# Four steps of the first message stage placed inside the end of the dense stage

**Trace summary.** The page is one execution under the profiler, slowest core; times in us unless marked ns, Lnnn a source line. Parts: engine busy times, 40 slices in busy tenths (PEclk is TensorE's granted clock), DMA queues, the critical chain, the costliest instruction groups (busy, mean ns, idle before and its releaser), DMA issues. The chain is left out here.

```text
span 3027.7 us, 42015 instructions
## 1 busy us (share of the span) xinstructions
PE 1860.5 (61%) x9549; PEld 1412.6 (47%) x9549; DVE 2305.8 (76%) x8951; ACT 1892.5 (63%) x5901; POOL 2116.1 (70%) x1971
## 2 busy tenths in 40 slices
PE   2768999776663566666656666743666663444453
PEld 1546676666653455444444444222666552222231
DVE  7998888676663999999999999576888874333332
ACT  1557999886662677777777777843777772222221
POOL 6775777288888777777777777775555527777777
PEclk9778999999896777888888777955887886555555
DMA  4768999566564778777777665077444433222222
GB/s 124 243 220 272 303 301 300 184 103 89 89 90 66 198 222 208 213 212 211 214 212 211 214 212 180 24 237 231 113 115 122 123 85 99 83 82 86 85 84 61
DMA packets 373302, 493.79 MB, mean 163 GB/s; under 512 B 65813, under 2 KB 194635, under 8 KB 373054
## 3 DMA queue, kind: packets, MB, share of 16 engines
q1 hardware_dynamic: 288382, 388.81, 41.5%
q0 software_dynamic: 84672, 102.29, 17.0%
HBM read 259.57 MB, written 232.90 MB: 163 GB/s over the span
## 5 line engine op out<-in xcount | busy, mean ns | idle before, releaser
L1180 POOL DMA_INDIRECT rows_ab<-state,src_row_t x392 | 395.0, 1008 | 288.5 <-ACT na_h L284 120.6
L755 POOL DMA_INDIRECT state<-rows_ab,end_t x196 | 304.9, 1555 | 113.8 <-ACT rows_ab L723 54.3
L910 PE MATMUL bank<-m1w,feat_a 128*128 128x128 f32 x1568 | 276.7, 334 | 161.0 <-DVE feat_b L819 105.2
L910 PEld LDWEIGHTS bank<-m1w,feat_a 128*128 128x128 f32 x1568 | 262.8, 248 | 226.0 <-issue 163.5
L245 DVE BATCH_NORM_STATS2 ne_stat<-rows_ab 128x6 f32<-128x128 f32 x392 | 85.2, 280 | 318.8 <-DMA rows_ab<-state,src_row_t 318.7
L937 POOL DMA_INDIRECT rows_o<-state,src_t x196 | 202.3, 1032 | 106.3 <-ACT nb_h L284 52.5
L268 ACT ACTIVATE ne_small<-ne_small,eps_col 128x4 f32<-128x4 f32 (+1 forms) x147 | 43.4, 295 | 351.4 <-DVE ne_small L263 351.4
L678 POOL DMA_INDIRECT src_row_t<-row_of,src_t x196 | 215.0, 1097 | 64.0 <-issue 64.0
L284 ACT ACTIVATE na_h<-xin,nd_small 128x128 f32<-128x128 f32 x528 | 234.8, 625 | 37.6 <-DVE nd_small L277 37.6
L594 POOL DMA_INDIRECT hidden<-e_rows,idx_t x196 | 195.8, 999 | 81.8 <-issue 59.5
L669 POOL DMA_INDIRECT row_of<-end_rows,end_t x196 | 203.2, 1037 | 59.8 <-issue 59.8
(11 more groups left out here) (242 smaller groups left out, 6631.0 us busy)
## 6 DMA issues: line engine op xcount, KB each, us to landing
state<-rows_o SPq DMA_DIRECT2D x244, 260.0 KB, 3.9
state<-xin SPq DMA_DIRECT2D x195, 256.0 KB
out_x<-feat_cd SPq DMA_DIRECT2D x195, 256.0 KB
rows_ab<-state SPq DMA_DIRECT2D x131, 260.0 KB, 4.3
xin<-in_x SPq DMA_DIRECT2D x131, 256.0 KB, 4.8
mask<-mask_line SPq DMA_DIRECT2D x196, 128.0 KB, 3.3
xin<-state SPq DMA_DIRECT2D x98, 256.0 KB, 2.7
xin<-state SPq DMA_DIRECT2D x64, 260.0 KB, 4.6
```

The source lines that it names most:

```text
L755: pool.indirect_dma_start(out=state, out_offset=index_of(end_t[:, 0, :], c, g), in_=messages[c % 4][:, g, :], in_offset=None, compute_op=A ...
L910: last = nc.tensor.matmul(banks[2 + b % 2][0:n, g * P:(g + 1) * P], feat_a[:, b % 2, g * P:g * P + n], W["m1w"][:, :], start=True, stop=True)
L1180: pool.indirect_dma_start(out=rows_ab[:, s, g, 0:width], out_offset=None, in_=source, in_offset=index_of(src_row_t[:, :], c, g), bounds_ch ...
```

**Old kernel.**

- median of 3 runs: 3023.56 us (3021.63 to 3023.91)
- profiled execution: 3029.46 us, span 3027.7 us
- mean granted TensorE clock: 0.781
- busy: PE, DVE, ACT, POOL: 61%, 76%, 63%, 70% of the span
- dense stage: up to about 578 us
- scatters of the message stage: 601 to about 966 us

**Computes.**

```python
h = jnp.maximum(_layernorm(x, axis=-1), 0.0)
x = x + _L0_gnn_ref(h, src, dst, L0_gnn_W, L0_gnn_b)

def _L0_gnn_ref(H, src, dst, W, b):
    gathered = H[dst]
    agg = jax.ops.segment_max(gathered, src, num_segments=N)
    deg = jax.ops.segment_sum(jnp.ones((src.shape[0],), jnp.float32), src, num_segments=N)
    H_neigh = jnp.where(deg[:, None] > 0, agg, 0.0)
    H_concat = jnp.concatenate([H, H_neigh], axis=1)
    return H_concat @ W.T + b
```

**Modification.** In the last step of the dense stage's loop and the three that drain it, each of the three computing engines also makes one step of the message stage (steps 0 to 3), behind its dense work of that step. The message loop then starts at step 4. The first four mask loads go out with the last dense loads' turn in SyncE's queue. All lags of the picking grow by four steps. VectorE's wait for all gathered rows moves to its first statistics, and the waits of ScalarE and TensorE for `index_made` stand behind the four steps.

```diff
-def run_steps(count, stages, slow_count=0):
+def run_steps(count, stages, slow_count=0, first=0, past=None):
-    steps = max([count + s[0] for s in stages if len(s) == 2] + [2 * (slow_count + s[1]) + s[0] for s in stages if len(s) == 3])
-    for n in range(steps):
+    steps = past or max([count + s[0] for s in stages if len(s) == 2] + [2 * (slow_count + s[1]) + s[0] for s in stages if len(s) == 3])
+    for n in range(first, steps):
...
+        HEAD = 4
+
+        def head_of(stages):
+
+            def head(t):
+                if t >= PAIRS - HEAD:
+                    run_steps(CHUNKS, stages, 0, t - PAIRS + HEAD, t - PAIRS + HEAD + 1)
+            return head
...
             index, kept = index_sync(sp), 4
+            masks = mask_load(sp, 0, scanned0, mask_in0)
...
+                if b == BLOCKS:
+                    sp.wait_ge(mask_out, 32)
+                    for c in range(4):
+                        masks(c)
...
-            sp.wait_ge(mask_out, 32)
             sp.wait_ge(columns_out, 16)
-            masks = mask_load(sp, 0, scanned0, mask_in0)
-            for c in range(4):
-                masks(c)
...
-                              (0, lambda t: nd.inverse(v, t)), (0, lambda t: nd.shift(v, t))])
+                              (0, lambda t: nd.inverse(v, t)), (0, lambda t: nd.shift(v, t)), (3, head_of(layer0_vector(v)))])
...
-                              (2, lambda t: copy(2 * t + 1)), (1, lambda t: relu(2 * t + 1))])
+                              (2, lambda t: copy(2 * t + 1)), (1, lambda t: relu(2 * t + 1)), (3, head_of(layer0_scalar(a)))])
...
-                              (2, lambda t: product(2 * t + 1)), (1, lambda t: turn(2 * t + 1))])
+                              (2, lambda t: product(2 * t + 1)), (1, lambda t: turn(2 * t + 1)),
+                              (3, head_of(layer0_tensor(p)))])
...
-            return [(1, one_hot), (0, square_off)]
+            return [(HEAD + 1, one_hot), (HEAD, square_off)]
...
-            return [(1, rows)]
+            return [(HEAD + 1, rows)]
...
-            return [(2, choose)]
+            return [(HEAD + 2, choose)]
...
-            l0_in.wait_all(v)
 
             def stats(c):
+                if c == 0:
+                    l0_in.wait_all(v)
                 ne.moments(v, c, 0, edge_row(c))
...
+            return [(0, stats), (1, lambda c: ne.inverse(v, c)), (3, maxima), (0, lambda c: ne.variance(v, c)),
+                    (1, lambda c: ne.shift(v, c)), (3, counts)] + pick_vector(v)
+
+        def layer0_vector_rest(v):
+            run_steps(CHUNKS, layer0_vector(v), 0, HEAD)
...
-            a.wait_ge(index_made, 1)
-            run_steps(CHUNKS, [(0, lambda c: ne.root(a, c)), (1, relu), (3, copy)] + pick_scalar(a))
+            return [(0, lambda c: ne.root(a, c)), (1, relu), (3, copy)] + pick_scalar(a)
...
-            layer0_scalar(a)
+            run_steps(CHUNKS, layer0_scalar(a), 0, HEAD)
...
-            layer0_tensor(p)
+            p.wait_ge(index_made, 1)
+            run_steps(CHUNKS, layer0_tensor(p), 0, HEAD)
```

More of the change, by code:

```diff
@@ L701, in counts @@
                 v.tensor_copy(messages[c % 4][:, :, P + 1], slice_of(count_t[:, 0, :], c, G)).then_inc(l0_counts.sem, 1)
-            run_steps(CHUNKS, [(0, stats), (1, lambda c: ne.inverse(v, c)), (3, maxima), (0, lambda c: ne.variance(v, c)),
-                               (1, lambda c: ne.shift(v, c)), (3, counts)] + pick_vector(v))
+            return [(0, stats), (1, lambda c: ne.inverse(v, c)), (3, maxima), (0, lambda c: ne.variance(v, c)),
+                    (1, lambda c: ne.shift(v, c)), (3, counts)] + pick_vector(v)
+        def layer0_vector_rest(v):
+            run_steps(CHUNKS, layer0_vector(v), 0, HEAD)
             wait(v, picked, CHUNKS)
@@ L744, in product @@
                 last.then_inc(l0_mm.sem, 1)
-            p.wait_ge(index_made, 1)
-            run_steps(CHUNKS, [(3, product), (2, turn)] + pick_tensor(p))
+            return [(3, product), (2, turn)] + pick_tensor(p)
         def scatter0_pool(pool, nrows):
@@ L1718, in _ @@
             v.reciprocal(norm_t[:, :], norm_t[:, :])
-            layer0_vector(v)
+            layer0_vector_rest(v)
             phase_end(v, "layer0")
```

**Effect.** New time over old: 0.9959, so close to no change.

| | before | changed |
|---|---|---|
| first comparison, median of 6 runs each | 3023.73 us | 3012.45 us (3008.88 to 3014.38) |
| ratio, 95% interval | | 0.9959 [0.9948, 0.9971] |
| profiled execution, its span | 3029.46, 3027.7 us | 3011.0, 3009.2 us |
| mean granted TensorE clock | 0.781 | 0.772 |

The change made the kernel 11.3 us faster. The forecast gain of 14.5 us lies between the two. The profiled execution before, 3029.46 us, was the longest of all of that kernel (the others took 3019.76 to 3028.05), so its span is not set against the one after; distances inside the traces are.

A forecast was written before the change was run, and what follows sets the result against it. The prediction took GpSimd's unbroken scatter row, released by the first message's copy, to bound the message stage. First scatter at about 586.5 instead of 601.0 gave 3023.6 - 14.5 = 3009.1 us; predicted 3009, range 3003 to 3016.

The forecast's parts named there:

- whatever the first scatter gains, the end of the stage gains: Message stage: 196 scatters of 1.555 us on GpSimd fill 601 to 966 us, so an earlier start moves the end equally.
- The sum: Seam of dense and message stages: delayed last dense sum plus the work behind it puts first scatter at about 586.5, 14.5 us earlier.
- One term: Dense end: one relu of 1.63 us and two roots of about 0.3 delay the last sum some 2.5 us, to about 580.7.
- The chain behind the sum: From last dense sum to first scatter: statistics 0.9, scan 1.19, relu 1.63, copy 0.6 us and a few handovers.
- The far end: End of message stage: picking now ends after the last message, but about 29 us are free before the next stage's first gather.
- The three steps more: Late picking at the message stage's end: three more steps of about 5 us still fit, both ends 14.5 us earlier.
- The loss that was named for this end: Rival: late picking needs over 12 us a step, delaying field copy and next stage; about 3031 us; slower was given 0.03.
- The mask loads: Around the dense stage's end: they fall where the DMA engines have already emptied and cost nothing visible.
- The total: Whole kernel: later stages only shift, so 3023.6 - 14.5 = 3009.1 us; faster by over 0.2% given 0.92.

The follow-up runs named there:

- second comparison: The changed kernel run again untouched beside the kernel before: 3008.76 us, median of 4 runs; ratio 0.9945 [0.9929, 0.9962].

**Why the prediction was right.**

- **The main cause: the first scatter of the message stage issues 13 to 14 us earlier, counted from the dense stage's end, chiefly because the picking no longer stands in front of the first message.** Measured from ScalarE's last dense root, the first scatter came after 33.6 us before the change and after 19.4 and 20.3 us in two traces of the changed kernel. With the picking alone moved four steps on, and nothing made inside the dense stage, it came after 22.9 us, and the kernel took 3011.5 us beside 3023.8: 10.7 of the 13.3 to 14.2 us.
- **In what way the picking stood there.** In the trace before, ScalarE finished the first message's relu at 587.40, but TensorE transposed it only at 593.17, after a picking product of 4.62 us that had itself waited 11.21 us for ScalarE; VectorE ran the scan at 596.63, after the picking's choices. ScalarE waited 3.03 us for the column loads, and with that wait taken away alone the stretch from root to scatter fell by only 2.15 us, to 31.4. A part of the price was TensorE's clock: it had idled for 11.21 us, its granted clock was 0.50, and its first picking product took 4.62 us where the next took 2.82. The Trainium skill, page "Perfetto Trace Analysis", section "Tensor Engine Instruction (MATMUL, LD_WEIGHTS)", says that ScalarE, VectorE and GpSimd are strict FIFO, while TensorE has a limited reordering, by which it can pull weight loads ahead of matmuls under way. The trace agrees for VectorE: it sat idle for 7.10 us until the first picking product was done, and a later message's statistics, behind the choices in its queue, started only at 595.28.
- **That whatever the first scatter gains, the end of the stage gains** was forecast from 196 scatters with nothing but small gaps of about 0.3 us, and held to a fraction of a microsecond. From the first scatter to the next stage's first gather it is 366.1 to 366.3 us in all seven traces, of six kernels. With the changed kernel's first scatter held until four messages were ready, 16.7 us later counted from the last dense root, the kernel took 3026.2 us beside 3008.8: 17.4 us came back as loss, although the first four messages had been made as early as before.
- **The sum: first scatter at 586.5 instead of 601.0.** Measured 586.38. One term was too small: the relu and the roots of the messages inside the dense stage's end were to delay the last dense sum by 2.5 us, and from last root to the end of that sum it went from 10.77 us to 13.70 and 14.28, so by 2.9 and 3.5. What the term left out was TensorE's clock: TensorE sat idle for 1.76 us ahead of the last products, its granted clock in the stretch from 578 to 582 us was 0.58, and the last product took 1.93 us instead of 1.07. The chain behind the sum (statistics, scan, one more relu, copy) was to take 5.8 us and took 5.66 in the one trace and 6.03 in the other, where the first message's product ran at half the clock. That 586.38 came so close was in part luck: the last dense root of that trace came 0.44 us earlier than before, which hid a part of the miss, and in the second trace the first scatter came at 588.81.
- **What the forecast did not tell apart.** It named both the message steps inside the dense stage's drain and the picking's delay, and gave no share to either. The shares are 10.7 us for the picking, 1.2 us for a reciprocal on VectorE that fell behind the first steps (with it moved too, 21.6 us from root to scatter), and 1.3 to 2.3 us for the overlap after its own cost. The overlap, the larger part of the diff, is the small part of the gain. The shares hold in this order, the picking moved first; the overlap with the picking left in its old place was not run.
- **The far end.** The late picking was to fit into the 29 us between its end and the next stage. It ended at 935.13, against the first gather at 952.47, with 17 us left. The three steps more were put at about 5 us each; in the trace the last steps took about 3 us each, once no message work stood between them. The loss that was named for this end, 3031 us, was tied to over 12 us a step, and that sum does not come out of its own numbers: with 29 us free and three steps more the gathers would begin to wait at about 10 us a step, and 22 us above the forecast would take (29 + 22) / 3 = 17 us a step.
- **The mask loads** were to cost nothing, as the DMA engines had emptied by then. They had not: the four loads issue from 558.33 in the changed kernel, and the share of busy time of the DMA engines was 0.59 from 556 to 560 us and 0.72 from 560 to 564. But no cost shows: the last dense root came at 565.70 to 568.50 with these loads and at 564.97 to 568.26 without.
- **The total.** 14.5 us were forecast and 11.3 measured first, with an interval of the ratio from 0.9948 to 0.9971 (15.7 to 8.8 us), then 15.0 us in the second comparison. The difference is no cost of a later stage: from the next stage's first gather to the end it took 2053.5 and 2056.7 us in the changed kernel, and before 2060.5, in an execution that was the longest of its kernel.

**What to carry to other kernels.**

Where a stage is one unbroken row of one engine's instructions, look for what releases the first of them, and take everything out of the way that this first item does not need: work that other engines do for a later purpose belongs behind the first items, even if those engines look idle there. Try that reordering by itself before overlapping two stages, since here it gave three quarters or more of the gain with four changed lags. A delay at the start of the row was paid here in full at the end, though four items lay ready in the buffers.

**What the runs showed beyond that.**

- Over the seven traces of six kernels, whose computing engines do the same work up to that mark, the last dense root came at times that differ by 3.5 us (564.97 to 568.50), and the time behind the message stage differs by 8.3 us (2052.2 to 2060.5); between the two traces of one and the same kernel it was 1.5 and 3.2 us. The 366 us of scatters between them repeated within 0.22 us. So the parts of a gain of 14 us were to be told apart only between two marks inside the traces.
- At this seam TensorE has little to do in either kernel, and its granted clock falls. The rows of stretches, with the busy times of PE, PEld, DVE, ACT and POOL and then the granted clock, first of the kernel before:

```profile
578.00:582.00 4.00, 0.00 (x0) 0.00 (x0) 3.84 (x16) 0.30 (x1) 0.00 (x0) 1.00 0.52 178
582.00:586.00 4.00, 0.00 (x0) 0.00 (x0) 1.74 (x13) 1.66 (x4) 0.00 (x0) 0.50 0.92 259
...
594.00:598.00 4.00, 2.56 (x16) 2.26 (x15) 3.93 (x25) 0.87 (x3) 0.00 (x0) 1.00 0.00 0
```

  and of the changed kernel:

```profile
574.00:578.00 4.00, 2.23 (x16) 1.48 (x14) 2.32 (x12) 4.00 (x13) 0.00 (x0) 1.00 0.34 127
578.00:582.00 4.00, 3.05 (x13) 2.06 (x12) 2.43 (x11) 0.23 (x1) 0.00 (x0) 0.58 0.22 86
...
590.00:594.00 4.00, 2.77 (x12) 2.36 (x12) 2.44 (x9) 3.51 (x8) 3.20 (x3) 0.50 0.38 33
```

  At 0.50 of full speed, 1.2 GHz, the eight matmuls of a message's product took 2.05 us against 1.16 at 2.4 GHz. Which messages meet the low level changes from kernel to kernel and from trace to trace. Before, the clock was back at 1.00 behind the picking's products, ahead of the first message's product, which took 1.16 us. In the changed kernel the second message met the low level in both traces and the third in one, and it cost nothing, since GpSimd was still busy with the one before. The first message met it in one of the two traces, with 2.08 us for its product, and with the picking alone moved, with 2.07 us; there it lies in the chain to the first scatter.
